# A selective-scan kernel: the next tile's small work moved to other places of the group loop

## What was changed

On TensorE and ScalarE the step sizes move from slot (group 1, 2) to (1, 3); the two gates from (4, 1) and (4, 2) to (4, 3) and (4, 4); the product `c_and_b` from (4, 4) to (4, 1); the state sum product from (5, 2) to (5, 1), so that it stands ahead of `gather_y`. On ScalarE the middle part of the softplus (three small functions, L966 to L970) moves from (3, 1) to (3, 3). On DVE the three softplus steps move from the early half of group 4's chain to its late half, and `multiply` moves from group 5 to the end of group 4.

```diff
 # TensorE, misc_use
-                if (gi, slot) == (1, 2):
+                if (gi, slot) == (1, 3):
                     step_sizes(T, nb)
...
-                if (gi, slot) in ((4, 1), (4, 2)):
-
-                    gates(T, nb, slot - 1)
-                if (gi, slot) == (4, 4):
+                if (gi, slot) == (4, 1):
                     c_and_b(T, nb)
-                if (gi, slot) == (5, 2):
+                if (gi, slot) in ((4, 3), (4, 4)):
+
+                    gates(T, nb, slot - 3)
+                if (gi, slot) == (5, 1):
                     sum_states(T)
 # ScalarE, misc_use
-                if (gi, slot) == (1, 2):
+                if (gi, slot) == (1, 3):
                     step_sizes(T)
...
                 if (gi, slot) == (3, 1):
                     b_and_c(T)
+                if (gi, slot) == (3, 3):
                     softplus(T, nb, 1, 1)
-                if (gi, slot) == (4, 1) and not T.first:
+                if (gi, slot) == (4, 3) and not T.first:
 
                     act.wait_ge(yg_ok, T.at(HALVES, 0))
-                if (gi, slot) in ((4, 1), (4, 2)):
-                    gates(T, nb, slot - 1)
-                if (gi, slot) in ((4, 4), (5, 2)):
+                if (gi, slot) in ((4, 3), (4, 4)):
+                    gates(T, nb, slot - 3)
+                if (gi, slot) in ((4, 1), (5, 1)):
                     T.misc += 1
 # DVE, states_sum and tile_steps
-                    dve.wait_ge(misc_full, T.at(PER, 2 * PER + (7 if first else LEAD + 10)))
+                    dve.wait_ge(misc_full, T.at(PER, 2 * PER + (7 if first else LEAD + 8)))
...
-                    if shared:
-                        multiply()
                     for n in (2, 3):
...
-                        if soft:
-                            delta_step(T, nb, 1, 2 * n - 4)
...
-                        if soft and n == 2:
-                            delta_step(T, nb, 1, 1)
...
                         gate(T, b, 0, 1)
+                    if soft:
+                        delta_step(T, nb, 1, 0)
                     k.after(m)
                     m = k.step(tt(y1, f[5], x[2], ALU.add))
                     assert k.step(tt(s[2], s[2], f[5], ALU.add)) == BOTH[2]
+                    if soft:
+                        delta_step(T, nb, 1, 1)
                     k.after(m)
                     m = k.step(tt(f[6], a[1], y1, ALU.mult))
                     assert m == USED[1]
+                    if soft:
+                        multiply()
...
                     assert k.step(tt(s[1], s[1], f[6], ALU.add)) == BOTH[1]
+                    if soft:
+                        delta_step(T, nb, 1, 2)
                     assert k.n == CPER
```

## The computation

```python
xz = xf @ W_in                      # xf: (16384 pixels, 8 tokens, 32)
xp, z = (xz[..., :DIN], xz[..., DIN:])          # DIN = 64
xs = concatenate([xp, xp[:, ::-1]], axis=0)     # both directions
x_dbl = xs @ W_x                    # 2 step sizes, 16 B, 16 C
delta = softplus(dts @ W_dt + b_dt + b_dt)
...
hst = exp(d_t[:, :, None] * A) * hst + (d_t * u_t)[:, :, None] * B_t[:, None, :]
y_t = einsum('bdn,bn->bd', hst, C_t)
...
y = (y1 + y2[:, ::-1] + skips) * gelu(z, approximate=False) @ W_out
y = x + group_norm(y)
```

## Baseline

| what | value |
|---|---|
| time, median of 3 (lowest, highest) | 8825.56 us (8822.13, 8830.97) |
| profiled execution: its own time, its span | 8831.0 us, 8829.2 us |
| DVE busy | 7170.0 us, 81% of the span |
| TensorE busy | 6603.6 us, 75% |
| GpSimd busy | 5727.5 us, 65% |
| ScalarE busy | 3476.5 us, 39% |
| mean granted TensorE clock | 0.729 |

### Profiler output for the unedited kernel

One profiled execution on the slowest core, in us unless ns is written; L12 is line 12 of the kernel. 1 busy time (PEld: TensorE's weight loads), 2 busy tenths in 40 slices (PEclk: granted clock), 3 DMA queues, 4 the chain that ended last, 5 costly groups with the idle time before them and its releaser, 6 DMA issues. The chain is left out here.

```text
span 8829.2 us, 88425 instructions
## 1 busy us (share of the span) xinstructions
PE 6603.6 (75%) x15536; PEld 2388.2 (27%) x15536; DVE 7170.0 (81%) x14849; ACT 3476.5 (39%) x4939; POOL 5727.5 (65%) x4570
## 2 busy tenths in 40 slices
PE   6677666799766666679976666767997666676799
PEld 1111111255211111125511111112551111111355
DVE  6999999854699999985479999998547999999853
ACT  4444444222444444422244444442234444444222
POOL 6888888320688888832068888882207888888220
PEclk6666666899666666689966666668996666666899
DMA  5565666200566656620056665661005665666100
GB/s 144 158 169 162 163 162 168 71 9 15 137 166 164 164 160 166 166 65 9 17 141 170 163 164 160 167 166 54 9 17 152 168 164 160 166 164 164 46 9 19
DMA packets 363914, 1072.66 MB, mean 121 GB/s; under 512 B 43056, under 2 KB 61880, under 8 KB 361400
## 3 DMA queue, kind: packets, MB, share of 16 engines
q1 hardware_dynamic: 363448, 1068.36, 44.4%
HBM read 992.69 MB, written 75.50 MB: 121 GB/s over the span
## 5 line engine op out<-in xcount | busy, mean ns | idle before, releaser
L484 POOL TENSOR_TENSOR arena<-arena 128x512 f32<-128x512 f32 x2048 | 2575.2, 1270 | 763.1 <-DVE arena L1414 282.9
L493 POOL TENSOR_TENSOR arena<-arena 128x512 f32<-128x512 f32 x2048 | 2718.3, 1358 | 370.2 <-DMA arena<-scr 365.8
L999 ACT ACTIVATE p_six<-arena,a_neg 128x512 f32<-128x512 f32 x1536 | 1032.6, 685 | 2202.6 <-DVE p_six L1386 1367.8
L618 PE MATMUL p_six<-arena,w_spread 32*128 32x512 f32 x1024 | 860.2, 932 | 471.4 <-DVE arena L1333 471.3
L637 PE MATMUL p_y<-arena,gather 128*32 128x512 f32 x4096 | 801.9, 868 | 38.6 <-POOL arena L484 37.6
L1374 DVE TENSOR_TENSOR p_six<-p_six,arena 128x256 f32<-128x256 f32 x2048 | 771.9, 423 | 3.5 <-POOL arena L493 3.5
L1379 DVE TENSOR_TENSOR arena<-p_six,arena 128x256 f32<-128x256 f32 x2048 | 763.8, 414 | 0.0
L529 POOL TENSOR_TENSOR arena<-img 128x320 f32 (+1 forms) x256 | 193.1, 792 | 821.3 <-DVE st L1529 475.0
L612 PE MATMUL p_misc<-arena,copy_b 32*128 32x512 f32 x512 | 529.3, 1134 | 198.7 <-ACT arena L981 193.4
L1358 DVE TENSOR_TENSOR p_six<-p_six,arena 128x512 f32<-128x512 f32 x512 | 356.2, 696 | 359.3 <-ACT p_six L999 274.4
L529 POOL TENSOR_TENSOR arena<-arena 128x320 f32 (+1 forms) x128 | 93.4, 762 | 854.6 <-PE p_six L828 690.5
(11 more groups left out here) (174 smaller groups left out, 12751.9 us busy)
## 6 DMA issues: line engine op xcount, KB each, us to landing
arena<-scr SPq DMA_DIRECT2D x1536, 512.0 KB, 4.8
arena<-scr SPq DMA_DIRECT2D x512, 256.0 KB, 5.1
scr<-arena SPq DMA_DIRECT2D x448, 128.0 KB, 3.5
xt<-in_x_pair SPq DMA_DIRECT2D x64, 256.0 KB, 4.8
arena<-in_x SPq DMA_DIRECT2D x4, 4096.0 KB, 12.4
out<-arena SPq DMA_DIRECT2D x32, 512.0 KB, 2.7
wx<-in_block SPq DMA_DIRECT2D x8, 1920.0 KB, 8.5
c_dsc<-in_dsc SPq DMA_DIRECT2D x1, 768.0 KB
```

What stands on the lines that cost most here:

```text
L484: nc.gpsimd.tensor_tensor(S[:, gi % 2, q, :], S[:, gi % 2, q, :], crep[:, buf, q, :], ALU.mult).then_inc(w_ready, 1)
L493: nc.gpsimd.tensor_tensor(g[:, gi % 2, q, :], du_s[:, q, :], brep[:, q, :], ALU.mult).then_inc(g_done, 1)
L618: mm(dec[:, q, :], w_spread[QS[q], gi % GPH, :], delta[QS[q], buf, gi // GPH, :], start=True, stop=True).then_inc(delta_mm, 1)
L999: fn(dec[:, q, :], src, ACT.Exp, scale=a_neg[:, gi:gi + 1]).then_inc(exp_done if q else exp0_done, 1)
```

## On the chip

The kernel now needs 1.2% more time.

The changed kernel takes 8932.2 us (median of 4 runs, 8925.02 to 8934.75), the kernel before 8826.26 us in the same runs: a ratio of 1.0119 (95% interval 1.0101 to 1.0136). It is slower by some 106 us. The profiled executions have spans of 8928.4 and 8829.2 us, so 99.2 us are to be found between the two traces.

What follows compares the result with a forecast made beforehand. DVE was taken as the limit in the scan, with only its waits to win: 3.0 us lost less 3.9 gained, 0.9 us a tile, about 54 us over 60 tiles, from 8825.6 to 8772 us; range 8680 to 8895.

Steps and rivals of the forecast that it cites:

- a wait at the gate: DVE's gate in group 4, needing the outputs of group 3: a new idle time of 3.0 us in each tile.
- the wait for the state sum: DVE ahead of the state sum: about half of its 74.6 us idle time, 1.2 us each, would go.
- slower case: Spread and gather at lower clock, about 2 us each: gate wait 5 us, state sum's wait stays; near 8928 us.
- wait ahead of a group's first step: DVE waiting for exponentials: 1.2 us ahead of group 2 and 0.5 us ahead of group 4 would go.
- wait for the logarithm: DVE ahead of the softplus sum: 100.4 us idle over 64 uses, 1.6 us each, would go.

## Looking back

### Why the prediction was wrong

It said 8772 us, faster; measured are 8932.2 us, slower. It named the mechanism that cost the most, a wait at the gate for a gather made late, but it gave the wait for the state sum the wrong sign. Its slower case (about 8928 us) is nearly the measured time, and that is luck: it had 5 us a tile at the gate and no change at the state sum, where 3.74 us came at the gate and 2.24 us more at the state sum, and it left out 1.1 us of gains.

**The main cause.** DVE stands idle at the gate of group 4, waiting for the outputs of group 3 in p_y: 240.0 us after, 15.6 before. The change puts on TensorE's queue, ahead of the gather of those outputs, a 3.78 us product that waits for the PSUM bank p_misc; it puts on ScalarE's queue three functions (3.5 us) ahead of the copy that frees that bank; and it takes away from DVE the softplus sums that it had to do before the gate. Three single edits of the changed kernel show it. With the product behind the gather, the wait is 15.6 us and the kernel takes 8792.76 us. With the three functions early, it is 74.3 us and 8835.71 us. With the gate behind two of the sums, it is 31.4 us and 8760.66 us. The first and the third each give back more than the 106 us that the change cost. It isn't the length of the product: with a gate's product of 2.07 us in its place the wait was still 190.9 us (8828.22 us), as that one too waits for ScalarE's copy. And the late sums, alone on the kernel before, do no harm: they gave 8795.72 us, 0.9957 of its time, with 15.6 us at the gate. The other moves weren't tried alone on the kernel before.

**The wait at the gate was foreseen, and too small.** Predicted were 3.0 us in each of 60 tiles, measured are 3.74 (224.4 / 60). The chain (three functions, copy, product, spread, gather) was right; the clock was right in half of the tiles. The prediction took spread and gather as 1.12 and about 1.1 us, from a place where the clock had risen to full behind the product. In 30 tiles of the changed kernel it had risen too, the gather took 1.06 us and the wait was 2.86 us in the mean; in the other 30 the clock stayed at 0.50, they took 2.07 and 1.94 us, and the wait was 4.62 us. So the lower clock is worth about 1.76 us in each of 30 tiles, 53 us in all, an estimate from these two means, and without it the term would have come out a little under the prediction. The change didn't bring this lower clock: in the kernel before, the spread and gather ahead of the gate took 2.04 to 2.07 and 1.94 us in all tiles, and DVE didn't wait for them. What decides the clock after such a product isn't shown by these runs; TensorE had been idle for 4.51 us ahead of the product that was followed by full clock in the kernel before, and for 6.20 us (full clock) and 3.37 us (lower clock) in two tiles after. The lower clock adds to the size of the wait but doesn't make it: with the product behind the gather, that gather took 1.93 to 1.94 us in every tile, and the wait was gone.

**The step that failed: the state sum's wait.** The prediction expected about half of the 74.6 us ahead of `times_du` to go, since its product was moved ahead of the gather. It rose to 209.1 us. `times_du` waits not only for its product but also for the gather of group 4 (it overwrites z, which that gather reads), so a product moved from behind the gather to ahead of it makes the last of the two no earlier; 197.8 of the 209.1 us end with the gather. Worse, that place is behind both gates, which are handed through p_misc to ScalarE and back, and these wait for DVE's `multiply`. With the state sum put back behind the gather the wait was 148.2 us; with the gates and the product in their old order and the multiply in group 5 again it was 131.4 us; with only the sums late on the kernel before it was 107.3 us. So the place of the product, the order in the bank and the late sums each have a part in it. The lower clock may have one too, which no run tries by itself: the state sum product took 2.07 us in 63 of its 64 uses after the change and 1.12 us in 62 before. How the wait divides between the hand-overs and the clock stays open. Of the gap between predicted and measured this is the largest term: 2.24 us a tile (134.5 / 60) where a gain of 0.6 stood.

**The other gains.** Without the half of the state sum's wait, 3.3 us a tile were expected; measured are 4.4. The two waits that were to fall gave just the 3.3, by luck, as both were mis-sized. The wait ahead of a group's first step gave 2.6 (155.2 / 60) where 1.7 stood. The wait for the logarithm gave 0.75 (45.2 / 60), not 1.6: 55.2 us of its 100.4 are still there after the change. They belong to the four sums at the start of an image (in the kernel before, 23.8 us ahead of the first and 10.3 ahead of the next), and the change leaves them as they were. A mean over 64 uses was taken for that of the 60. And 1.1 us a tile (65.8 / 60) came that nobody had counted: the sums themselves got shorter, 1.22 to 1.28 us each (medians) instead of 1.57 to 1.63. Before, they fell into a row of GpSimd multiplies; after, none of them started behind a running one. The statistics of the output tile, whose outputs stand behind the later step sizes in p_misc, took 0.4 back; that term was not tried by itself.

**The sum.** Predicted: 3.0 less 3.9, a gain of 0.9 us a tile. Measured by the same terms: 3.74 for the gate, 2.24 for `times_du` and 0.44 for the statistics, less 4.44 of gains, a loss of 2.0 us a tile, 119 us; DVE's other lines bring it to the 99 us between the spans. A term with the wrong sign, worth three times the predicted net gain, decided it.

### What to carry to other kernels

When a piece of work is moved ahead of another in an in-order queue, ask what the overtaken one feeds and when its consumer will come, and add every wait of the piece that overtakes: here the wait for a shared PSUM bank was worth as much as the product itself. If the same change also brings the consumer forward, the two add up. Before a product is pulled forward, look for what else its consumer waits for, as an earlier product gains nothing where another input still comes last. And take a mean wait apart by uses before multiplying it: four start-up waits, 55.2 us together, among 64 uses turned 0.75 us into 1.6. The clock at one place of a queue isn't the clock at another: the same spread and gather had full clock in half of the tiles only.

### What the runs showed of the hardware

DVE's softplus sums, which have two inputs in SBUF, and GpSimd's multiplies held each other up. The sums on 128x1024 take 1.22 to 1.28 us alone; one that starts just after a GpSimd multiply (1.27 us) took 2.28 us, and a multiply that starts just after a sum took 2.19 us. The Trainium skill says in "SBUF — State Buffer", under "Who interferes with whom", that a DVE instruction with two SBUF inputs contends with a GpSimd instruction that reads SBUF, and that the order of issue decides which of the two is blocked; this trace agrees, with 2.28 against 1.22 us on DVE's side and 2.19 against 1.27 us on GpSimd's. In the kernel before, the three sums fell into a row of four GpSimd multiplies, which took 7.90 us. The same row took 4.98 us in the changed kernel:

```profile
803.69 7.90 POOL L493 TENSOR_TENSOR arena<-arena 128x512 f32<-128x512 f32 x4
```

```profile
811.67 4.98 POOL L493 TENSOR_TENSOR arena<-arena 128x512 f32<-128x512 f32 x4
```

The first line is of the kernel before, the second of the changed one. The tensor-tensor steps of the chain, which have an operand in PSUM, keep their length beside the same multiplies (L1399 has a mean of 689 ns in the changed kernel, as L1402 before).

The whole scan's TensorE clock fell with the change, from a mean of 0.63 to 0.60 in windows of 1500 us, while TensorE's busy time over the span rose from 6603.6 to 6811.0 us for the same instructions.
